# A graph layer on one core: the negative branch of the leaky ReLU on ScalarE, and bias rows loaded once

### Which function is being tuned?

```python
h = maximum(layernorm(x), 0)
v = (h @ W_loop.T + b_loop) * sigmoid(h @ W_loop.T @ Wg_loop.T + bg_loop)
x = x + relu((adj.T == 1) @ v)            # first layer
h = maximum(layernorm(x), 0)
h = h @ W_w.T + W_b                       # second layer
e = (h @ Q_w.T + Q_b) @ (h @ K_w.T + K_b).T / sqrt(128)
e = where(e >= 0, e, 0.2 * e)             # leaky ReLU
e = where(adj == 0, -1e9, e)
x = x + relu(softmax(e) @ h)
```

### What does the change do?

The negative branch of the leaky ReLU was one VectorE operation per group, `max((SLOPE - 1) * e, steep)`. It becomes four ScalarE activations, one per graph, that compute `relu((SLOPE - 1) * e + bias)` with the negated row constant as bias. The negated means are no longer formed; the normalisations subtract the mean. The bias rows are loaded once into one partition and spread by a product with ones; the first group's gate bias enters by products ahead of its gates. The orders of the engines' lists, of the loads and of the stores change, and the second half of the last store is issued by ScalarE. The diff is cut; the reordering of the inner groups is left out.

```diff
...
-        neg_means = [sb(f"neg_means{r}", [128, 2, PER]) for r in two]
...
-        WgT, QwT, KwT = (sb(n, [128, 128]) for n in ("WgT", "QwT", "KwT"))
+        QKT = sb("QKT", [128, 2 * D])
+        AC = sb("AC", [128, 2, D + 1])
...
-            engine.dma_start(rows[0:96:32, k * D:(k + 1) * D], t[name].to_broadcast([3, D])).then_inc(rows_in, 16)
+        def load_rows(engine):
+            for k, name in enumerate(("L0_gnn_b_loop", "L0_gnn_bg_loop", "L1_gnn_W_b")):
+                row = t[name] if k < 2 else t[name].unsqueeze(0)
+                engine.dma_start(bias_row[:, k * D:(k + 1) * D], row).then_inc(rows_in, 16)
...
-            pool.tensor_scalar(neg_means[r][:, :, :], moments[r][:, :, :, 0], -1.0, 0.0, ALU.mult, ALU.add)
...
-                ins = pool.tensor_scalar(graph(xn0[r], b), graph(x[g % X_RING], b), neg_means[m][:, 0, b:b + 1],
-                                         rstd[0][m][:, b:b + 1], ALU.add, ALU.mult)
+                ins = pool.tensor_scalar(graph(xn0[r], b), graph(x[g % X_RING], b), mv[0][m][:, b, 0:1],
+                                         rstd[0][m][:, b:b + 1], ALU.subtract, ALU.mult)
...
+        def fold_rows(act):
+            act.wait_ge(rows_spread, 1)
+            nc.scalar.activation(rows[:, 0:D], b_pv[:, 4 * D:5 * D], ACT.Copy, scale=0.5)
+            nc.scalar.activation(rows[:, D:3 * D], b_pv[:, 5 * D:7 * D], ACT.Copy).then_inc(rows_moved, 1)
...
+        def steep_branch(act, S, g, half=None):
+
+            r = g % 2
+            act.wait_ge(S["hwS"], counted_to(g, half))
+            if g < LAST:
+                act.wait_ge(S["e_masked"], g + 1)
+            else:
+                act.wait_ge(S["scores"], counted_to(g, half))
+            wait(act, S["logits"], PER * g)
+            e = b_agg if half == 1 else b_e
+            for b in graphs_of(half):
+                ins = nc.scalar.activation(graph(steep, b), graph(e, b), ACT.Relu, scale=SLOPE - 1.0,
+                                           bias=hW[r][:, b, STEEP:STEEP + 1])
+            ins.then_inc(S["steep"], 1)
...
-        def steep_branch(dve, S, g):
-            dve.wait_ge(S["hwS"], g + 1)
-            dve.wait_ge(S["e_masked"], g + 1)
-            wait(dve, S["logits"], PER * g)
-            nc.vector.scalar_tensor_tensor(by_graph(steep), by_graph(b_e), SLOPE - 1.0,
-                                           hW[g % 2][:, :, STEEP:STEEP + 1].to_broadcast([128, PER, D]), ALU.mult, ALU.max)\
-                .then_inc(S["steep"], 1)
...
         def vector_program(dve, S):
             first_statistics(dve, S, 0, half=0)
             first_statistics(dve, S, 0, half=1)
-            fold_gate_rows(dve)
             first_norm(dve, S, 0, half=0)
             first_statistics(dve, S, 1)
             first_norm(dve, S, 0, half=1)
+            fold_gate_row(dve)
             fold_gate_rest(dve)
+            first_statistics(dve, S, 2)
             fold_turned(dve)
-            first_statistics(dve, S, 2)
...
+        def bias_first_gates(pe, half):
+
+            two = slice(graphs_of(half)[0], graphs_of(half)[-1] + 1)
+            pe.wait_ge(rows_in, 48)
+            nc.tensor.matmul(hg_view[:, two, 0:D], halves[:, :], bias_row[:, 0:D].unsqueeze(1).to_broadcast([1, 2, D]),
+                             start=True, stop=False)
+            nc.tensor.matmul(hg_view[:, two, D:2 * D], ones[:, :], bias_row[:, D:2 * D].unsqueeze(1).to_broadcast([1, 2, D]),
+                             start=False, stop=False)
...
+        def spread_rows(pe):
+            pe.wait_ge(rows_in, 48)
+            nc.tensor.matmul(b_pv[:, 4 * D:7 * D], ones[:, :], bias_row[:, :], start=True, stop=True).then_inc(rows_spread, 1)
...
-            pe.wait_ge(scores_in, 48)
-            for k in range(3):
-                ins = nc.tensor.matmul(b_pv[:, 3 * D + k:3 * D + k + 1], bias_row[:, k * D:(k + 1) * D], ones[:, 0:1],
-                                       start=True, stop=True)
...
         def tensor_program(pe, S):
+            spread_rows(pe)
             turn_gate_weights(pe)
-            keep_busy(2)
+            bias_first_gates(pe, 0)
+            turn_score_weights(pe)
+            gate_product(pe)
             turn_first(pe, S, 0, half=0)
-            gate_product(pe)
-            turn_score_weights(pe)
+            bias_first_gates(pe, 1)
             turn_first(pe, S, 0, half=1)
             pe.wait_ge(gates_folded, 3)
-            gates(pe, S, 0, half=0)
-            gates(pe, S, 0, half=1)
+            first_gates(pe, S, 0)
+            first_gates(pe, S, 1)
+            turn_first(pe, S, 1, h0T=1)
             query_key_products(pe)
-            turn_first(pe, S, 1, h0T=1)
             relational(pe, S, 0)
...
```

More of the change, by code:

```diff
@@ L153, in build @@
         v_bias = sb("v_bias", [128, 1])
[L154 to L157, removed]
+        rows = sb("rows", [128, 2 * D + HW_COLS])
+        gate_rows = rows[:, 0:2 * D]
+        hw_row = rows[:, 2 * D:2 * D + HW_COLS]
+        rest = sb("rest", [128, D])
+        parts = sb("parts", [128, D], BF16)
         over = sb("over", [128, GROUPS])
@@ L205, in graph, with each_graph @@
             return tile[:, b * D:(b + 1) * D]
-        def twice(row):
-            return row.unsqueeze(1).to_broadcast([128, 2, row.shape[1]])
+        def each_graph(row, count=PER):
+            return row.unsqueeze(1).to_broadcast([128, count, row.shape[1]])
         def by_graph(tile):
@@ L221, in build @@
         products_in = sem("products_in")
-        scores_in = sem("scores_in")
+        column_in = sem("column_in")
+        score_columns_in = sem("score_columns_in")
+        rows_spread = sem("rows_spread")
+        rows_moved = sem("rows_moved")
         turned = sem("turned")
@@ L593, in scalar_program @@
             relu_first(act, S, 1)
-            fold_queries_keys(act)
+            mask(act, S, 0)
             one_hot(act, S, 1)
-            one_hot(act, S, 2)
             gate_tanh(act, S, 1)
             relu_first(act, S, 2)
-            mask(act, S, 0)
+            one_hot(act, S, 2)
+            fold_queries_keys(act)
+            gate_tanh(act, S, 2)
+            mask(act, S, 1)
             fold_scores(act)
-            one_hot(act, S, 3)
-            mask(act, S, 1)
-            gate_tanh(act, S, 2)
@@ L604, in scalar_program @@
             relu_second(act, S, 0)
             relu_first(act, S, 3)
+            v_to_sbuf(act, S, 0)
+            one_hot(act, S, 3)
+            gate_tanh(act, S, 3)
+            relu_second(act, S, 1)
             one_hot(act, S, 4)
-            v_to_sbuf(act, S, 0)
-            gate_tanh(act, S, 3)
             relu_first(act, S, 4)
-            relu_second(act, S, 1)
-            gate_tanh(act, S, 4)
+            steep_branch(act, S, 0)
+            mask(act, S, 2)
             v_to_sbuf(act, S, 1)
@@ L613, in scalar_program @@
             exponentials(act, S, 0)
-            mask(act, S, 2)
+            gate_tanh(act, S, 4)
+            relu_second(act, S, 2)
+            one_hot(act, S, 5)
+            relu_first(act, S, 5)
             pT_to_sbuf(act, S, 0)
-            relu_second(act, S, 2)
-            relu_first(act, S, 5)
-            mask(act, S, 3)
+            steep_branch(act, S, 1)
+            one_hot(act, S, 6)
+            v_to_sbuf(act, S, 2)
             exponentials(act, S, 1)
             relu_second(act, S, 3)
-            v_to_sbuf(act, S, 2)
@@ L634, in scalar_program @@
+            v_to_sbuf(act, S, 3)
+            mask(act, S, 4)
+            attention(act, S, 1)
+            exponentials(act, S, 2)
+            relu_first(act, S, 7)
+            relu_second(act, S, 4)
+            gate_tanh(act, S, 6)
+            one_hot(act, S, 7)
+            steep_branch(act, S, 3)
             pT_to_sbuf(act, S, 2)
-            relu_first(act, S, 7)
-            mask(act, S, 4)
-            mask(act, S, 5)
             v_to_sbuf(act, S, 4)
+            one_hot(act, S, 8)
@@ L639, in scalar_program @@
             exponentials(act, S, 3)
+            attention(act, S, 2)
+            relu_first(act, S, 8)
             relu_second(act, S, 5)
             gate_tanh(act, S, 7)
-            attention(act, S, 2)
+            steep_branch(act, S, 4)
             pT_to_sbuf(act, S, 3)
-            relu_first(act, S, 8)
-            one_hot(act, S, 8)
-            one_hot(act, S, 9)
             v_to_sbuf(act, S, 5)
+            mask(act, S, 5)
             exponentials(act, S, 4)
+            attention(act, S, 3)
@@ L649, in scalar_program @@
             relu_second(act, S, 6)
+            mask(act, S, 6)
+            relu_first(act, S, 9)
             gate_tanh(act, S, 8)
-            attention(act, S, 3)
             pT_to_sbuf(act, S, 4)
-            relu_first(act, S, 9)
-            mask(act, S, 6)
+            steep_branch(act, S, 5)
+            mask(act, S, 7)
+            v_to_sbuf(act, S, 6)
             exponentials(act, S, 5)
-            v_to_sbuf(act, S, 6)
             relu_second(act, S, 7)
             attention(act, S, 4)
```

(174 more changed lines are left out.)

356 lines of the change are left out of this document (150 added, 206 removed), and 1 row of the table NAMES.

### Where does the old version spend its time?

The page is one execution under the profiler, slowest core; times in us unless marked ns, Lnnn a source line. Parts: engine busy times, 40 slices in busy tenths (PEclk is TensorE's granted clock), DMA queues, the critical chain, the costliest instruction groups (busy, mean ns, idle before and its releaser), DMA issues.

```text
span 145.4 us, 3735 instructions
## 1 busy us (share of the span) xinstructions
PE 134.4 (92%) x1045; PEld 120.6 (83%) x1045; DVE 122.2 (84%) x527; ACT 104.8 (72%) x286; POOL 113.0 (78%) x212
## 2 busy tenths in 40 slices
PE   7699969999999999999999999999999998999830
PEld 2379958989898989989898989898989896989620
DVE  0999988979998989899989999998789697898760
ACT  0556764475695987699789689885698958799910
POOL 8688799995969796999999896989698936763330
PEclk9999999999999999999999999999999999999997
DMA  3798270204220527040555500422002050023143
GB/s 88 214 297 216 77 198 21 72 2 144 77 74 0 144 78 215 0 128 24 144 146 149 147 0 0 137 82 77 0 5 71 3 147 5 0 72 108 51 119 94
DMA packets 26136, 13.17 MB, mean 91 GB/s; under 512 B 889, under 2 KB 26114, under 8 KB 26114
## 3 DMA queue, kind: packets, MB, share of 16 engines
q1 hardware_dynamic: 25830, 12.78, 30.7%
q10 hardware_dynamic: 284, 0.13, 0.3%
HBM read 8.72 MB, written 4.19 MB: 89 GB/s over the span
## 4 chain that ended last, share of the span: by engine, by line
PE 79%; POOL 5%; DVE 5%; issue 3%; DMA 2%; ACT 1%; POOLq 0%; DVEq 0%
PE b_agg L1191 9%; PE b_e L1222 9%; PE b_hg L1209 9%; PE b_turn L1113 9%; PE b_v L1200 9%; PE b_pv L1231 8%; PE b_hg L1168 8%; PE b_hg L1181 8%; PE b_v L1113 5%; DMA pool_of_tiles<-in_x 2%; PE b_hg L1178 2%; POOL pool_of_tiles L400 2%; POOL pool_of_tiles L416 1%; DVE bn L745 1%; PE b_hg L1154 1%
## 5 line engine op out<-in xcount | busy, mean ns | idle before, releaser
L745 DVE BATCH_NORM_STATS2 bn<-pool_of_tiles 128x6 f32<-128x128 f32 x128 | 27.6, 277 | 3.0 <-DMA pool_of_tiles<-in_x 2.6
L409 POOL TENSOR_SCALAR pool_of_tiles<-pool_of_tiles,neg_means,roots 128x128 f32<-128x128 f32 x60 | 28.1, 480 | 1.3
L400 POOL TENSOR_SCALAR pool_of_tiles<-pool_of_tiles,neg_means,roots 128x128 f32<-128x128 f32 x60 | 27.0, 463 | 0.5
L416 POOL TENSOR_TENSOR pool_of_tiles<-att,pool_of_tiles 128x512 f32<-128x512 f32 x15 | 19.0, 1273 | 6.6 <-ACT att L509 6.6
L379 POOL TENSOR_TENSOR roots<-variances,minus_half 128x8 f32<-128x8 f32 x13 | 21.3, 1641 | 0.0
L545 ACT ACTIVATE p<-logits,neg_max 128x128 f32<-128x128 f32 x64 | 20.5, 399 | 0.6 <-DVE neg_max L843 0.6
L1191 PEld LDWEIGHTS b_agg<-vals,onehot 128*128 128x128 f32 x128 | 15.9, 191 | 4.0 <-issue 3.8
L1231 PE MATMUL b_pv<-hW,pT 128*128 128x129 f32 x128 | 17.1, 276 | 1.0 <-ACT att L509 0.7
L509 ACT ACTIVATE att<-b_pv,rinv 128x128 f32<-128x128 f32 x60 | 17.1, 373 | 1.0 <-DVE rinv L865 1.0
L1191 PE MATMUL b_agg<-vals,onehot 128*128 128x128 f32 x128 | 17.1, 277 | 0.6 <-issue 0.6
L1209 PE MATMUL b_hg<-w_hw,pool_of_tiles 128*128 128x130 f32 x128 | 17.2, 276 | 0.0
(11 more groups left out here) (148 smaller groups left out, 273.8 us busy)
## 6 DMA issues: line engine op xcount, KB each, us to landing
adj<-in_adj SPq DMA_DIRECT2D x16, 256.0 KB, 2.9
pool_of_tiles<-in_x SPq DMA_DIRECT2D x15, 256.0 KB, 2.8
out<-pool_of_tiles SPq DMA_DIRECT2D x15, 256.0 KB, 2.3
out<-pool_of_tiles SPq DMA_DIRECT2D x2, 128.0 KB, 2.8
pool_of_tiles<-in_x ACTq DMA_DIRECT2D x1, 128.0 KB, 2.9
pool_of_tiles<-in_x SPq DMA_DIRECT2D x1, 128.0 KB, 2.6
W_loop<-in_L_gnn_W_loop SPq DMA_DIRECT2D x1, 64.0 KB, 2.1
Wg_loop<-in_L_gnn_Wg_loop SPq DMA_DIRECT2D x1, 64.0 KB, 2.0
```

The costliest lines, as they stand in the source:

```text
L400: ins = pool.tensor_scalar(graph(xn0[r], b), graph(x[g % X_RING], b), neg_means[m][:, 0, b:b + 1], rstd[0][m][:, b:b + 1], ALU.add, ALU.mult)
L409: ins = pool.tensor_scalar(graph(xn1[r], b), graph(x1[g % Y_RING], b), neg_means[r][:, 1, b:b + 1], rstd[1][r][:, b:b + 1], ALU.add, ALU.mult)
L745: ins = nc.vector.bn_stats(bn[k][r][:, b, :], graph(tile, b))
```

### How fast was the old version?

| | before |
|---|---|
| time, median of 3 runs | 147.43 us (147.39 to 147.52) |
| the profiled execution: its time, its span | 147.22 us, 145.4 us |
| TensorE (PE) busy | 134.4 us, 92% |
| VectorE (DVE) busy | 122.2 us, 84% |
| GpSimd (POOL) busy | 113.0 us, 78% |
| ScalarE (ACT) busy | 104.8 us, 72% |
| TensorE's share of the chain that ended last | 79% |

### What did the forecast say?

The prediction took TensorE to set the pace. From 147.4 us it subtracted 0.7 (head) and 0.6 (GpSimd and waits) and added 0.4 (end), giving 146.5 us, range 144.4 to 148.6.

### What happened to the run time?

The kernel now needs 23.6% more time.

The changed kernel takes 182.25 us (median of 4 runs, 180.23 to 182.3) where the kernel before took 147.48 us in the same comparison; the ratio is 1.236, 95% interval 1.2265 to 1.2459. It is slower by 34.8 us. Executions more than 1.5% above the fastest of their kernel are left out of the ratios and of the differences read from them.

What follows compares the result with a forecast made beforehand.

Steps and rivals of the forecast that it cites:

- the term for GpSimd: Chain before the third group's work: GpSimd loses its negated means, 0.20 us; booked as 0.6 us gain with the waits.
- The premise that TensorE sets the pace: Inner groups: TensorE busy throughout 24-40 and 60-80 us, so moving the branch pays only where TensorE waits.
- The price of the moved branch: Four small ScalarE activations per group at 0.285 us each, 1.14 us a group.
- the load on ScalarE: Between 60 and 80 us: ScalarE rises from 16.57 to 19.3 of 20 us, hidden if the order avoids waits.
- The rival named as the strongest: ScalarE makes others wait, about 0.2 us in eleven inner groups, 1.14 at the end; about 149 us; slower: 0.32.
- The term for the head: Head: less VectorE work before the first normalisation, six bias products off TensorE's path to second-half gates; 0.7 us gain.
- The end: 130 to 136 us: the last groups' branch falls on a nearly full ScalarE, partly hidden; 0.4 us loss.

### Why was the prediction wrong?

The prediction was 146.5 us; the kernel takes 182.25. The main cause of the loss is the subtraction in the normalisations on GpSimd. The change took the mean itself as operand and replaced the add of a negated mean by a subtract. One such operation on 128x128 elements went from 463 and 480 ns to 813 and 831 ns, 120 times: 97.4 us of GpSimd where it was 55.1. GpSimd was then busy for 150.8/16 = 9.4 us a group, where TensorE needed 134.4/16 = 8.4 us in the kernel before, so GpSimd set the pace. With the negated means put back alone, the changed kernel took 152.1 us, 30 us less; 2.4 of these lie in the head, where GpSimd is not waited for, so this part is worth some 28 of the 34.8 us. With the subtraction alone put into the kernel before, it took 173.36 us. With the same operand added where it should be subtracted, the changed kernel took 152.5 us and the operations 485 and 496 ns, so it is the operation and not where its operand lies. The profiles show how the loss arises: against the kernel with the negated means back, TensorE stands idle for 20.1 us more of its span (30.5 against 10.4) and is busy for 10.4 us more (150.0 against 139.6) with as many products. Products behind the waits took longer, eight of them 1.71 us where they took 0.89 in the kernel before, and the granted clock read 0.79 in the mean between 24 and 40 us.

- The step that failed is the term for GpSimd: "GpSimd loses its negated means, 0.20 us on the chain", booked as a gain of 0.6 us with the waits. The removed operations were priced and the edit of the operations that stay was not: their price was taken to be that of an add, without saying so. In the kernel before only VectorE subtracted the mean, and what that costs on GpSimd stood in no row. There was no room for it either: GpSimd had a mean share of 78%, but 19.29 of 20 us between 60 and 80 us. In place of the gain the normalisations took some 350 ns more each, GpSimd was busy for 19.45 of 20 us, and TensorE waited 20.8 us for their tiles. The booked gain itself did not show: with the mean added and no negated means formed the kernel took 152.5 us, with them 152.1.
- The premise that TensorE sets the pace fell with it. It held again once the negated means were back: TensorE busy for 20.00 of 20 us between 60 and 80 us.
- The price of the moved branch was right: 0.285 us an activation was taken, 0.292 was measured. So was the load on ScalarE, 19.3 of 20 us against 18.84 with the negated means back. The rival named as the strongest, a ScalarE that others wait for at about 149 us, was not what made the kernel slow. With the branch put back on VectorE in a kernel that had the negated means and was otherwise equal, the time went up from 152.35 to 155.24 us.
- The term for the head had the wrong sign: a gain of 0.7 us was booked. The first product of the first layer started at 18.32 us, and at 15.93 us with the negated means back, where it was 12.34. TensorE ran at the lower of its two speeds there: the eight products of the first gates took 3.41 us, against 1.72 in the kernel before. The added bias products were to fit where TensorE stood waiting; instead TensorE worked through the head from 1.69 us on without a wait, and they took 4.0 us of it (2.7 us with the negated means back). The Trainium skill, TensorE: Matmul & The Clock Gate, Part 1, says that the low clock is the default and that activity lifts it; the traces agree in the two speeds, and show the clock falling again in a head in which TensorE was busy throughout. With the opening products on dense ones, and started 0.6 us sooner, only 1.2 us of the head came back. With the bias products taken from all partitions the first gates took 1.73 us, but a late load had held TensorE for 2.9 us ahead of them and the kernel was no faster, so what holds the clock down is not shown.
- The end was booked at a loss of 0.4 us. With the negated means back the span was 150.0 us against 145.4, and 3.6 us of these 4.6 lie before the first product of the first layer, so about 1.0 us is left for all that follows, with ScalarE busy for the whole of 130 to 141 us. Up to that much may come from a full ScalarE at the end, as the rival had it; no run separates it.

### What carries over to other kernels?

Price the operations that a change edits as carefully as those that it removes: another arithmetic operation on the same engine and shape has no price until a row shows one, and here the engine that did it was the third in busy time and became the limit. A mean share of 78% hides stretches in which an engine is already full. When an engine goes from there to full throughout, look at the mean time of its own lines before looking for a wait. A term worth tenths of a microsecond deserves the question of what it would be if its operation were not the same.

### What did the runs show of the hardware?

On GpSimd a two-step operation with scalars per row on 128x128 float elements took 463 to 496 ns as add and multiply in six kernels, whether the scalar came from the tile of the negated means or from that of the means themselves, and 805 to 831 ns as subtract and multiply in two. On VectorE four such subtractions of the same shape took 332 ns each in the mean in the kernel before. The Trainium skill, GPSIMD Engine Reference, section 2.1, describes an add of two tensors on GpSimd as an ordinary loop in the engine's microcode. If the operation here is such a loop too, a price that hangs on the arithmetic would be in keeping with that; no run here looks inside it.

The record of the granted clock does not always agree with the durations: in the changed kernel it reads 1.00 from 8 to 16 us, while the products of 256 columns in the first gates, from 13.79 us on, took 634 ns in the mean and 379 ns in the kernel before. With the negated means back the same products were as slow, 3.41 us for eight, and the record read 0.62 and 0.53 in the two stretches of 4 us that hold them. So the low speed of the changed kernel's head is read from the durations.
